# Six of ten tiles of x laid out transposed by the host, and the edges' preparation moved forward

**Trace summary.** One profiled execution on the slowest core, in us unless ns is written; L12 is line 12 of the kernel. 1 busy time (PEld: TensorE's weight loads), 2 busy tenths in 40 slices (PEclk: granted clock), 3 DMA queues, 4 the chain that ended last, 5 costly groups with the idle time before them and its releaser, 6 DMA issues.

```text
span 513.4 us, 7812 instructions
## 1 busy us (share of the span) xinstructions
PE 495.0 (96%) x2983; PEld 426.4 (83%) x2983; DVE 374.9 (73%) x644; ACT 226.6 (44%) x382; POOL 74.6 (15%) x72
## 2 busy tenths in 40 slices
PE   3999999999999999999999999999999999999995
PEld 2889989988988998898888888888888888888885
DVE  4846885599889999998955555557598877877623
ACT  5865443415966666668722222334133323322201
POOL 1362213100000000000000000000083333332300
PEclk9999999999999999999999999999999999999999
DMA  9972273404013235237911111000023322222211
GB/s 253 230 241 83 80 225 116 130 2 114 2 46 109 87 98 144 81 123 275 323 49 41 40 43 49 31 0 1 0 80 95 87 81 73 68 80 81 80 43 44
DMA packets 22186, 49.15 MB, mean 96 GB/s; under 512 B 4798, under 2 KB 10709, under 8 KB 22018
## 3 DMA queue, kind: packets, MB, share of 16 engines
q1 hardware_dynamic: 20879, 44.66, 29.5%
q10 hardware_dynamic: 1008, 3.67, 2.0%
q0 software_dynamic: 256, 0.26, 0.2%
HBM read 33.05 MB, written 16.85 MB: 97 GB/s over the span
## 4 chain that ended last, share of the span: by engine, by line
PE 89%; DVE 5%; ACT 3%; issue 1%; DMA 1%; ACTq 0%; SPq 0%; DVEq 0%
PE ps L1330 11%; PE ps L1595 9%; PE ps L1597 9%; PE ps L1596 9%; PE ps L1489 8%; PE ps L1577 7%; PE ps L1578 7%; PE ps L1576 7%; PE ps L1399 4%; PE ps L1548 2%; PE ps L1418 2%; PE ps L1550 2%; PE ps L1549 2%; PE ps L1562 1%; PE ps L1380 1%; PE ps L1374 1%
## 5 line engine op out<-in xcount | busy, mean ns | idle before, releaser
L1595 PE MATMUL ps<-h_hi,att_hi 125*125 125x512 f32 (+1 forms) x190 | 73.5, 387 | 0.0
L1596 PE MATMUL ps<-h_lo,att_hi 125*125 125x512 f32 (+1 forms) x190 | 72.6, 382 | 0.0
L1597 PE MATMUL ps<-h_hi,att_lo 125*125 125x512 f32 (+1 forms) x190 | 72.5, 382 | 0.0
L1576 PE MATMUL ps<-wg,gT_hi 128*125 128x512 f32 x160 | 63.7, 398 | 0.0
L1577 PE MATMUL ps<-wg,gT_hi 128*125 128x512 f32 x160 | 63.1, 394 | 0.0
L1578 PE MATMUL ps<-wg,gT_lo 128*125 128x512 f32 x160 | 63.0, 394 | 0.0
L1489 PE MATMUL ps<-msg_hi,adj_hi 125*125 125x288 f32 x180 | 50.2, 303 | 0.2 <-ACT adj_hi L596 0.2
L1489 PE MATMUL ps<-msg_lo,adj_hi 125*125 125x286 f32 x180 | 45.9, 295 | 0.0
L471 POOL TENSOR_TENSOR some<-first_att 125x625 f32<-125x625 f32 x1 | 2.4, 2440 | 276.4 <-DVE first_att L1159 276.4
L691 ACT ACTIVATE em<-ps,rinv 125x512 f32<-125x512 f32 (+1 forms) x21 | 14.0, 668 | 64.2 <-DVE hp L1203 64.2
L1597 PEld LDWEIGHTS ps<-h_hi,att_lo 125*125 125x125 f32 x190 | 35.2, 186 | 7.9
(11 more groups left out here) (215 smaller groups left out, 1116.8 us busy)
## 6 DMA issues: line engine op xcount, KB each, us to landing
xt<-in_x SPq DMA_DIRECT2D x10, 448.0 KB
xh_scratch<-xt SPq DMA_DIRECT2D x10, 448.0 KB
xt<-xh_scratch SPq DMA_DIRECT2D x10, 448.0 KB
x_scratch<-xt SPq DMA_DIRECT2D x10, 448.0 KB
x1t<-x_scratch SPq DMA_DIRECT2D x10, 448.0 KB
xr<-x_scratch SPq DMA_DIRECT2D x10, 448.0 KB
out_x<-xr SPq DMA_DIRECT2D x19, 224.0 KB
wg_raw<-in_L_gnn_W ACTq DMA_DIRECT2D x7, 512.0 KB, 7.4
```

The source lines that it names most:

```text
L1576: M.matmul(to, hi, wg[k][:, 0, cut], start=n == 0, stop=False)
L1595: M.matmul(to, hi[:, s, :], h_hi[:, s, cut], start=s == 0, stop=False)
L1596: M.matmul(to, hi[:, s, :], h_lo[:, s, cut], start=False, stop=False)
L1597: return M.matmul(to, lo[:, s, :], h_hi[:, s, cut], start=False, stop=s == TILES - 1)
```

**Starting point.**

- median of 3 runs: 514.81 us (514.27 to 515.99)
- the profiled execution: 515.2 us, its span 513.4 us
- TensorE matmul busy: 495.0 us (96%)
- VectorE busy: 374.9 us (73%)
- ScalarE busy: 226.6 us (44%)
- GpSimd busy: 74.6 us (15%)
- granted TensorE clock: 0.998 of full speed
- span from 0 to 100 us: TensorE, VectorE, ScalarE busy: 90.10, 64.59, 54.38 us

**Computes.**

```python
h = relu(layernorm(x))                       # per row
norm_x = weight * h * rsqrt(mean(h**2) + 1e-6)
out = norm_x @ W_root + bias
for r in range(2):                           # edge types
    msg = norm_x[src] @ W_rel[r] * (edge_type == r)
    out += segment_sum(msg, dst) / max(count_r, 1)
x = x + h + elu(out) @ wo                    # first layer
h = relu(layernorm(x))
x = x + gat(h, W, a, src, dst)               # second layer, attention over edges
```

**Patch.** The host hands over x a second time, laid out so that each tile is already transposed. For tiles 4 to 9 the transposed tile is loaded, VectorE subtracts each node's mean from it, ScalarE takes relu for the high part and VectorE forms the low part; the row's 1/deviation is left out of the product and multiplied into the scale that the messages get. A node's mean lies along the other axis there, so a product with the identity spreads it over all partitions, placed among the products of the tile before. The untransposed tile is still loaded and normalised, for the residual and the mean of squares. The pieces of the edges' preparation stand one to two tiles earlier in every engine's order.

```diff
 # sync (DMA)
+            def load_x_turned(t, b):
+                if t >= TURNED + 2:
+                    sp.wait_ge(S["hT_lo_rdy"], data(t - 2))
+                sp.dma_start(x_t[b][:], x_turned[t].rearrange("p (k n) -> p k n", n=T)).then_inc(S["xt_in"][b], 16)
...
             load_x(5, 1)
+            load_x_turned(4, 0)
+            load_x_turned(5, 1)
...
+                if TURNED + 2 <= t + 1 < TILES:
+                    load_x_turned(t + 1, (t + 1) % 2)
+                if t == 4:
+                    store_list()
                 if t == 5:
-                    store_list()
-                if t == 6:
                     spread_list()
 # gpsimd
-            pipeline((residual, 0), steps=(AHEAD, TILES - 2))
+            pipeline((residual, 0), steps=(AHEAD, TILES - 3))
             gather_windows()
 # scalar
+            def high_parts(t, b):
+                act.wait_ge(S["centred"], t - TURNED + 1)
+                act.wait_ge(S["g_ps"], room(t))
+                A.activation(hT_hi[b][:], x_t[b][:], ACT.Relu).then_inc(S["hT_hi_rdy"], 1)
...
-            normed(4, 0, 2)
             messages(1, 1, 0)
             pads()
-            pipeline((transposed, 1), (messages, 2), (normed, -1), steps=(AHEAD, TILES + 1))
+            transposed(3, 1, 1)
+            normed(4, 0, 2)
+            for t in range(AHEAD, TILES):
+                messages(t - 2, t % 2, t // 2 - 1)
+                high_parts(t, t % 2)
+                if t + 1 < TILES:
+                    normed(t + 1, 1 - t % 2, (t + 1) // 2)
+            messages(TILES - 2, 0, TILES // 2 - 1)
 # vector
             def mean_square(t):
                 dve.wait_ge(S["rm_rdy"], data(t))
-                V.reciprocal(stats1[:, bass.ds(t, 1), 5], stats1[:, bass.ds(t, 1), 5]).then_inc(S["rms_rdy"], 1)
+                last = V.reciprocal(stats1[:, bass.ds(t, 1), 5], stats1[:, bass.ds(t, 1), 5])
+                if t >= TURNED:
+                    last.then_inc(S["rs1_rdy"], 1)
+                    dve.wait_ge(S["rs1_rdy"], t - TURNED + 1)
+                    last = V.tensor_tensor(stats1[:, bass.ds(t, 1), 5], stats1[:, bass.ds(t, 1), 5], stats1[:, bass.ds(t, 1), 2], ALU.mult)
+                last.then_inc(S["rms_rdy"], 1)
+
+            def centred(t, b):
+                dve.wait_ge(S["xt_in"][b], (t - b) * 8 + 16 - 8 * TURNED)
+                dve.wait_ge(S["mean_ps"], t - TURNED + 1)
+                V.tensor_tensor(x_t[b][:], x_t[b][:], bank(b, P, T).unsqueeze(1).broadcast_to([P, KT, T]), ALU.subtract).then_inc(S["centred"], 1)
+
+            def turned_low_parts(t, b):
+                dve.wait_ge(S["hT_hi_rdy"], data(t))
+                V.scalar_tensor_tensor(hT_lo[b][:], x_t[b][:], 0.0, hT_hi[b][:].bitcast(F32), ALU.max, ALU.subtract).then_inc(S["hT_lo_rdy"], 1)
...
-            def stage1(first, end):
-                pipeline((transposed, 1), (messages, 2), (moments, -1), steps=(first, end))
+            def step1(t):
+                messages(t - 2, t % 2, t // 2 - 1)
+                centred(t, t % 2)
+                mean_square(t)
+                turned_low_parts(t, t % 2)
+
+            def next_moments(t):
+                moments(t + 1, 1 - t % 2, (t + 1) // 2)
...
+            quotients()
+            messages(1, 1, 0)
+            transposed(3, 1, 1)
+            listed()
             moments(4, 0, 2)
-            messages(1, 1, 0)
-            stage1(AHEAD, 5)
-            quotients()
-            stage1(5, 6)
-            listed()
-            stage1(6, 7)
+            step1(4)
+            list_picks()
+            next_moments(4)
+            step1(5)
             picks()
-            stage1(7, 8)
+            next_moments(5)
+            step1(6)
             spans_of_windows()
-            stage1(8, 9)
-            stage1(9, 10)
+            next_moments(6)
+            step1(7)
+            next_moments(7)
             window_keys()
+            step1(8)
+            next_moments(8)
+            windows_found()
+            step1(9)
             first_rows(range(0, 2))
-            stage1(10, 11)
+            messages(TILES - 2, 0, TILES // 2 - 1)
+            first_rows(range(2, 4))
             missing()
-            first_rows(range(2, 2 * NG))
-            stage1(11, 12)
+            first_rows(range(4, 8))
+            messages(TILES - 1, 1, TILES // 2 - 1)
+            first_rows(range(8, 2 * NG))
 # tensor
             def products(t, b, d):
                 pe.wait_ge(S["hT_lo_rdy"], data(t))
                 pe.wait_ge(S["g_dve"], room(t))
                 for n in range(2):
...
+                    for k in range(KT):
+                        if (n, k) == (0, 3) and AHEAD - 1 <= t < TILES - 1:
+                            means(t + 1)
+                        if (t, n, k) == (5, 1, 0):
+                            picked()
+                        if (t, n, k) == (6, 1, 4):
+                            windows_transposed()
...
+            def means(t):
+                b = t % 2
+                pe.wait_ge(S["var_rdy"], data(t))
...
+                M.matmul(bank(b, P, T), mv[b][:, 0:1].broadcast_to([T, P]), ident[0:T, 0:T], start=True, stop=True).then_inc(S["mean_ps"], 1)
...
-            stage1(AHEAD, 8)
-            picked()
-            stage1(8, 10)
-            windows_transposed()
-            stage1(10, 11)
-            total()
+            transposed(3, 1, 1)
+            stage1(2, TILES - 1)
             last_products()
```

More of the change, by code:

```diff
@@ L4, with rgcn_gat_kernel @@
 from contextlib import ExitStack
-def rgcn_gat_kernel(nc, x, src, dst, edge_type, ln_weight, w_rel, w_root, conv_bias, wo_weight, w_gat, a_gat, out):
+def rgcn_gat_kernel(nc, x, x_turned, src, dst, edge_type, ln_weight, w_rel, w_root, conv_bias, wo_weight, w_gat, a_gat, out):
     F32, R32, BF16, F16 = mybir.dt.float32, mybir.dt.float32r, mybir.dt.bfloat16, mybir.dt.float16
@@ L49, in rgcn_gat_kernel @@
     AHEAD = 4
+    TURNED = 4
     BAND = 112
@@ L53, in rgcn_gat_kernel @@
     ROUND = 12582912.0
+    XT_AT = (2 * TILES * N - 2 * 4 * KT * T) // 32 * 32
     EPS_LN, EPS_T5, EPS_GAT, SLOPE = 1e-5, 1e-6, 1e-5, 0.1
@@ L151, in rgcn_gat_kernel @@
         zero_adj_of.close()
+        turned_of = ExitStack()
+        sb(turned_of, "below_x_t", [P, XT_AT // 2], BF16)
+        x_t = [sb(turned_of, f"x_t{b}", [P, KT, T], F32) for b in range(2)]
+        turned_of.close()
         counts = sb(ctx, "counts", [T, TILES, N], U16)
@@ L257, in rgcn_gat_kernel @@
             last_in list_rdy list_out spans_out xlist_in picks_rdy rows_rdy span_rdy win_in wkeyp_rdy found_rdy total_rdy win_16 sum_16 zero_used zero_out x1_half o_half hot_ready x_ready dot_rdy
-            half_hT half_hi half_lo diag_rdy logit_rdy first_u first_v first_e first_p first_hi first_lo""".split() + ["ticks"]
+            mean_ps centred rs1_rdy half_hT half_hi half_lo diag_rdy logit_rdy first_u first_v first_e first_p first_hi first_lo""".split() + ["ticks"]
         S = {n: sem(n) for n in names}
-        for n in ("x_in", "x_ahead", "xh_out", "xh_ahead", "xb_in", "x1_in", "xr_in", "x1_out", "out_done"):
+        for n in ("xt_in", "x_in", "x_ahead", "xh_out", "xh_ahead", "xb_in", "x1_in", "xr_in", "x1_out", "out_done"):
             S[n] = [sem(f"{n}{b}") for b in range(2)]
@@ L461, in _ @@
             more_constants()
-            pipeline((residual, 0), steps=(AHEAD, TILES - 2))
+            pipeline((residual, 0), steps=(AHEAD, TILES - 3))
             gather_windows()
-            pipeline((residual, 0), steps=(TILES - 2, TILES))
+            pipeline((residual, 0), steps=(TILES - 3, TILES))
             def att_sum(t, b, d):
@@ L500, in norm @@
                 act.wait_ge(S["rstd_rdy"], data(t))
-                act.wait_ge(S["hT_ps"], room(t))
+                if t < TURNED + 2:
+                    act.wait_ge(S["hT_ps"], room(t))
                 act.wait_ge(S["xh_rdy"], room(t))
@@ L844, in listed, with list_picks @@
                 V.scalar_tensor_tensor(comb[:], quot[:, 1], -float(T), comb[:], ALU.mult, ALU.add).then_inc(S["list_rdy"], 1)
-            def picks():
+            def list_picks():
                 dve.wait_ge(S["more_consts"], 1)
@@ L853, in picks @@
                 floors(last_q[:, 1], last_q[:, 0], WD)
+            def picks():
                 for g in range(CG):
@@ L884, in window_keys, with windows_found @@
                          by_slot(wkey[:, 1]), two(bank(7, P, SLOTS * WINDOWS)), two(kk[:, 0])))
+            def windows_found():
                 link(V.tensor_scalar(kk[:, 1], wkey[:, 0], 0.0, None, ALU.is_ge))
@@ L1363, in products @@
                 for n in range(2):
-                    last = split_products(bank(2 + 2 * b + n, T, FB), [
-                        (hT_hi[b][:, k, :], hT_lo[b][:, k, :], w_hi[:, k, n, :], w_lo[:, k, n, :]) for k in range(KT)])
+                    for k in range(KT):
[5 more added lines that the diff above has]
+                            windows_transposed()
```

(22 more changed lines are left out.)

**Effect.** Run time went up by 1.0%.

The changed kernel takes 520.78 us (median of 6 runs, 519.99 to 521.88), the kernel before beside it 515.55 us. The ratio is 1.0101, with a 95% interval of 1.0084 to 1.0116: 5.2 us slower. The profiled execution took 521.88 us with a span of 520.0 us; it is the slowest of the six, so its span is about 1 us longer than a usual one.

The account below looks back on a forecast made before the run. TensorE was taken to bound the first stage before, a VectorE-ScalarE ring with preparation inside it after. 514.8 us plus 6 (5.3 for the last tile's products, about 0.9 for the first hot rows) gave about 520.5 us, range 513.5 to 524.5.

Parts of the forecast that it names:

- TensorE bounds this stretch before: Steady part of the first stage: TensorE's products run without a gap; 4.7 us of transposes go, about 1.5 us of products come.
- VectorE and ScalarE form a ring of 10.7 us: First stage, changed order: no overlap between VectorE and ScalarE, so a turn takes 10.7 us against 9.7 us of TensorE.
- Preparation in the ring, 6.3 us: Edges' preparation ahead of the moments: 4 us for picks, 2.3 for spans; last tile's low parts at 113.2 us.
- The first one-hot rows: End of the first stage: the first hot rows, made only after the last tile's low parts, add about 0.9 us.
- VectorE's later start of the next stage: VectorE enters the next stage with two groups of rows fewer; its idle time was mostly to absorb this.
- Nothing more is lost behind that: Later stages: the forecast sum held no term for any loss there.
- The sum, about 520.5 us: Whole kernel: 514.8 us plus 6 us gives about 520.5 us; slower was given 0.76.
- The strongest way to the other side: First stage: ring shorter than TensorE's 9.7 us, so the transposes' saving stands, 511.5 us; faster was given 0.17.

**Why the prediction was right, and which of its terms were off.**

The main cause of the slowdown is a new ring of dependences between VectorE and ScalarE that takes longer than TensorE's products. In the changed order, one tile's low parts, the next tile's moments, norm and squares, the high and low messages of the tile before, the centring, the high parts and the low parts follow one another with no overlap: 10.4 us a tile, against about 9.6 us that TensorE needs where nothing holds it, and three pieces of the edges' preparation, 1.5, 2.1 and 2.2 us, lie inside it. When ScalarE alone was told to evict the high messages ahead of the next norm, the ring fell to 7.2 us and the time from 520.8 to 516.1 us. With the transposed tiles loaded one tile earlier and the windows transposed later in TensorE's order as well, the time was 512.7 us, 2.4 us below the kernel before. So the transposes' saving is real, and the order had eaten it and 5 us more. Ring and preparation act together: the short ring of 7.2 us has room for the preparation under TensorE's 9.6 us, the long one has not.

Point by point:

- *TensorE bounds this stretch before; the change frees 4.7 us of it and adds 1.5 us.* Right. A spread mean costs about 0.2 us, 1.3 us for six. In the kernel that took 512.7 us, where 0.4 us of waiting is left in the stretch, the last tile's products begin 3.5 us earlier than before.
- *VectorE and ScalarE form a ring of 10.7 us.* This is the mechanism, and it is right. Measured 10.36 to 10.45 us. The high parts take 1.04 us, not 1.2, and the centring and the low parts overlap their neighbours by about 0.1 us each.
- *Preparation in the ring, 6.3 us; with it the last tile's low parts come at 113.2 us.* The preparation took 5.7 us; they came at 110.5 us. Five rings too long by 0.3 us, 0.6 us less preparation and a start 0.6 us earlier make the 2.7 us. The delay of the last tile's products was thus 2.8 us against 5.3 forecast. This is the term that was most mis-sized.
- *The first one-hot rows, made only after the last low parts, add 0.9 us.* TensorE waited 0.5 us for them; with all that lies between, the offset grew by 0.9 us.
- *VectorE's later start of the next stage is mostly absorbed by its idle time.* This step failed. From the first message product to the second layer the offset grew by another 0.9 us. TensorE's waits for two operands that VectorE makes, yT_hi and yb, are 0.8 and 0.7 us instead of 0.4 and 0.4, and the chain that ended last now runs through VectorE's one-hot rows from 126.7 to 134.7 us, while in the kernel before it stayed on TensorE until 131.1 us.
- *Nothing more is lost behind that.* The sum had no term there. In the profiled executions the offset grew by another 2.0 us around 245 to 265 us, where VectorE waited 2.9 us for a tile of x instead of 0.7, and TensorE then 1.5 us for split weights. Every kernel with the change, whatever its order, shows 1.2 to 2.0 us of this; the kernel before with only the additional input shows none.
- *The sum, about 520.5 us.* Its terms, 514.8, 5.3 and 0.9, make 521.0. That the measured 520.8 us lies so near is luck, because misses cancel. The offset where the messages begin was 2.5 us smaller than forecast. Behind it 2.9 us were missing by the profiled executions and about 1.5 us by the medians (5.2 less 3.7). And the kernel before, at 515.55 us over six runs, is 0.7 us slower than the 514.8 us of the three runs that the sum starts from.
- *The strongest way to the other side, a ring shorter than TensorE's time for a tile, 511.5 us.* It needed another order: 512.7 us, with the high messages first on ScalarE and the two edits on top of it. The changed kernel as it stood never had it: TensorE already waits for the low parts of tile 5.

Two explanations that the trace offered were tested and fell. TensorE's largest new wait is its stop for the means, 3.3 us; with the mean products placed after 24 products instead of 9 the stops vanish, the waits for low parts take their place, and the kernel takes 520.96 us. And the preparation alone isn't the cause. Left in its place, it didn't keep the ring from shrinking to 7.2 us nor the time from falling to 516.1 us. Moved behind the moments, it gives back 2.8 us (518.0 us), while TensorE then waits 2.5 us for the gathered windows and 1.1 us for the picks, whose uses the change had also moved forward.

What remains open is why the load of a tile of x near 250 us, in a stretch in which the DMA engines are busy throughout in both kernels, lands 1.3 to 2.3 us later behind its store in all kernels with the change (16.4 to 17.2 us, against 15.1 and 14.9 us in the two without it).

The Trainium skill's page "Perfetto Trace Analysis", section "Optimization Strategy", advises to find the gaps on the most contended engine and which semaphore ends them. Here the list of TensorE's gaps is led by the stops for the means, and placing the mean products later shows that the gap just moves (520.96 us); what bound was one step behind, in the two engines that feed TensorE.

**What to carry to other kernels.**

Before moving work between engines, write down the ring: start at one engine's operation, follow it across all engines until the same operation of the next tile, with each engine's program order as an edge, and add the durations, with everything else that an engine must do in between. If the sum stays above the bound engine's time per tile over many tiles, the saving on the bound engine is lost, though neither engine of the ring looks full (here, from 60 to 80 us, VectorE was busy for 13.8 and ScalarE for 5.8 of 20 us). Here one swap in one engine's order, of an operation that only needs old data ahead of one that needs new, opened it. Expect the waits next in line (here, the loads and the gathered windows) to show only once the first is gone, and judge a fix after they are mended too: the swap alone took 516.1 us, with them 512.7 us.

**What the runs showed of the hardware.**

VectorE's tensor operations on float32 data in SBUF can stretch to the length of a GpSimd operation beside them. The three pick operations took 1.26 us alone and 3.38 us when GpSimd's residual, 2.56 us, ran at the same time. One operation on 110x375 float32 took 2.64 us in the kernel before, where GpSimd had started 0.3 us ahead of it, and 0.55 us in the changed kernel, where it ran alone. The Trainium skill's page "SBUF — State Buffer", section "Who interferes with whom", says that the two engines share a port pair as a lock for a whole instruction, and that the one that issues second waits; these rows agree:

```profile
60.30 2.54 POOL L438 TENSOR_TENSOR xt<-ht,xt 125x1024 f32<-125x1024 f32 x1 [7.81 <-ACT ht L503]
60.61 2.64 DVE L843 SCALAR_TENSOR_TENSOR comb<-comb,edges_f 110x375 f32<-110x375 f32 x1
```

A full transpose of a tile in eight blocks costs TensorE 0.78 us, 0.1 us for each, though each has a duration of 0.27 us in the records: in this dense sequence the start-to-start distance is the price.
